# Causal attention over a tile's own key blocks, with the exponentials taken out of PSUM and three tiles in flight

## The diff under test

Tile i, the (i mod 8)-th of its batch element, computes scores, maximum, exponentials, turned blocks and products for its first (i mod 8)+1 key blocks only. The mask table becomes one 128 x 128 block, added in place in PSUM to the last block. The exponentials read PSUM and write S. The small vectors get four buffers and pT two. TensorE issues scores(i+2), turn(i+1), values(i); ScalarE exponent(i+2), then the copies of tile i+1; VectorE maximum(i+2), then the output of tile i-1. The copy of q goes from VectorE to ScalarE, and VectorE makes all four normalisations before it copies the values, which get a bank for each group.

```diff
--- before.py
+++ after.py
@@ -600,126 +600,155 @@
         q_mm, xv_mm, s_mm, s_turn, out_mm = signals("b_q_mm b_xv_mm b_s_mm b_s_turn b_out_mm")
-        exp1_out, pT1_out, QT_out, XV_out, S_out, nmx_out, rs_out, oadd_out = signals(
-            "b_exp_out b_pT_out b_QT_out b_XV_out b_S_out b_nmx_out b_rs_out b_add_out")
+        exp1_out, pT1_out, QT_out, XV_out, nmx_out, rs_out, oadd_out = signals(
+            "b_exp_out b_pT_out b_QT_out b_XV_out b_nmx_out b_rs_out b_add_out")
         def causal_attention():
             with ExitStack() as own:
                 def sl(name, *shape):
                     return own.enter_context(nc.sbuf_tensor("b_" + name, list(shape), F32))
                 wqk, wov = sl("wqk", P, D), sl("wov", P, D)
-                future = sl("future", P, 2 * L - P)
+                future = sl("future", P, P)
                 QT = sl("QT", P, NT * P)
                 XV = sl("XV", P, NT, D)
-                S, pT = sl("S", P, 2, L), sl("pT", P, L)
-                mx, nmx, sm, rs = (sl(n, P, 2) for n in ("mx", "nmx", "sm", "rs"))
+                S, pT = sl("S", P, 2, L), sl("pT", P, 2, L)
+                mx, nmx, sm, rs = (sl(n, P, 4) for n in ("mx", "nmx", "sm", "rs"))
                 load((wqk[:, :], t["b_wqk"]), (wov[:, :], t["b_wov"]), (future[:, :], t["b_future"]))
                 fence()
+                def blocks(i):
+                    return i % TB + 1
+                def halves(i):
+                    return [(0, min(4, blocks(i)))] + ([(4, blocks(i))] if blocks(i) > 4 else [])
+                def turns(i):
+                    return sum(len(halves(j)) for j in range(i))
                 def pe():
                     def scores(i):
                         bank = 2 * (i % 2)
                         if i >= 2:
-                            te.wait_ge(S_out, i - 1)
-                        for n in range(2):
-                            at = A_WIN + (i // TB) * L + n * 512
-                            m = te.matmul(PS[:, bank + n, :], QT[:, i * P:(i + 1) * P], XNT[:, at:at + 512], start=True, stop=True)
+                            te.wait_ge(exp1_out, i - 1)
+                        for n, (lo, hi) in enumerate(halves(i)):
+                            at = A_WIN + (i // TB) * L + lo * P
+                            m = te.matmul(PS[:, bank + n, 0:(hi - lo) * P], QT[:, i * P:(i + 1) * P], XNT[:, at:at + (hi - lo) * P],
+                                          start=True, stop=True)
                         m.then_inc(s_mm)
+                    def turn(i):
+                        te.wait_ge(exp1_out, i + 1)
+                        for n, (lo, hi) in enumerate(halves(i)):
+                            if i >= 1:
+                                te.wait_ge(pT1_out, turns(i))
+                            for c in range(lo, hi):
+                                m = te.transpose(PS[:, 4 + n, (c - lo) * P:(c - lo + 1) * P], S[:, i % 2, c * P:(c + 1) * P], ident[:, :])
+                            m.then_inc(s_turn)
                     def values(i):
-                        par = i % 2
-                        te.wait_ge(exp1_out, i + 1)
-                        for n in range(2):
-                            if i >= 1:
-                                te.wait_ge(pT1_out, 2 * (i - 1) + n + 1)
-                            for j in range(4):
-                                c = 4 * n + j
-                                m = te.transpose(PS[:, 4 + n, j * P:(j + 1) * P], S[:, par, c * P:(c + 1) * P], ident[:, :])
-                            m.then_inc(s_turn)
                         if i >= 2:
                             te.wait_ge(oadd_out, i - 1)
-                        for n in range(2):
-                            te.wait_ge(pT1_out, 2 * i + n + 1)
-                            for c in range(4 * n, 4 * n + 4):
-                                m = te.matmul(PS[:, 6 + par, 0:D], pT[:, c * P:(c + 1) * P], XV[:, (i // TB) * TB + c, :],
-                                              start=(c == 0), stop=(c == TB - 1))
-                            m.then_inc(out_mm)
-                    for g in range(NG):
-                        par = g % 2
-                        norm_turn(g, xn4[:, par, :, :])
+                        for n, (lo, hi) in enumerate(halves(i)):
+                            te.wait_ge(pT1_out, turns(i) + n + 1)
+                            for c in range(lo, hi):
+                                m = te.matmul(PS[:, 6 + i % 2, 0:D], pT[:, i % 2, c * P:(c + 1) * P], XV[:, (i // TB) * TB + c, :],
+                                              start=(c == 0), stop=(c == blocks(i) - 1))
+                        m.then_inc(out_mm)
+                    for g in range(NG):
+                        norm_turn(g, xn4[:, g % 2, :, :])
                         te.wait_ge(xT_out, g + 1)
                         if g >= 2:
                             te.wait_ge(QT_out, g - 1)
-                            te.wait_ge(XV_out, g - 1)
-                        te.matmul(PS[:, 1 + par, :], wqk[:, :], kept_T(g), start=True, stop=True).then_inc(q_mm)
+                        te.matmul(PS[:, 1 + g % 2, :], wqk[:, :], kept_T(g), start=True, stop=True).then_inc(q_mm)
                         for j in range(4):
                             at = A_WIN + (4 * g + j) * P
-                            m = te.matmul(PS[:, 3 + par, j * D:(j + 1) * D], XNT[:, at:at + P], wov[:, :], start=True, stop=True)
+                            m = te.matmul(PS[:, 3 + g, j * D:(j + 1) * D], XNT[:, at:at + P], wov[:, :], start=True, stop=True)
                         m.then_inc(xv_mm)
                     te.wait_ge(QT_out, NG)
                     te.wait_ge(XV_out, NG)
                     scores(0)
+                    scores(1)
+                    turn(0)
                     for i in range(NT):
+                        if i + 2 < NT:
+                            scores(i + 2)
                         if i + 1 < NT:
-                            scores(i + 1)
+                            turn(i + 1)
                         values(i)
                 def act():
                     def exponent(i):
-                        par = i % 2
+                        width, par, k = blocks(i) * P, i % 2, i % 4
                         ac.wait_ge(nmx_out, i + 1)
                         if i >= 2:
-                            ac.wait_ge(rs_out, i - 1)
-                        ac.activation(S[:, par, :], S[:, par, :], ACT.Exp, bias=nmx[:, par:par + 1],
-                                      accum_out=sm[:, par:par + 1]).then_inc(exp1_out)
+                            ac.wait_ge(s_turn, turns(i - 1))
+                        if i >= 4:
+                            ac.wait_ge(rs_out, i - 3)
+                        ac.activation(S[:, par, 0:width], flat(2 * par, 2 * par + 2)[:, 0:width], ACT.Exp, bias=nmx[:, k:k + 1],
+                                      accum_out=sm[:, k:k + 1]).then_inc(exp1_out)
+                    def turned(i):
+                        for n, (lo, hi) in enumerate(halves(i)):
+                            ac.wait_ge(s_turn, turns(i) + n + 1)
+                            if i >= 2:
+                                ac.wait_ge(out_mm, i - 1)
+                            ac.copy(pT[:, i % 2, lo * P:hi * P], PS[:, 4 + n, 0:(hi - lo) * P]).then_inc(pT1_out)
                     for g in range(NG):
                         norm_copy(g, kept_T(g))
+                        ac.wait_ge(q_mm, g + 1)
+                        ac.copy(QT[:, g * 512:(g + 1) * 512], PS[:, 1 + g % 2, :]).then_inc(QT_out)
                     exponent(0)
+                    exponent(1)
+                    turned(0)
                     for i in range(NT):
+                        if i + 2 < NT:
+                            exponent(i + 2)
                         if i + 1 < NT:
-                            exponent(i + 1)
-                        for n in range(2):
-                            ac.wait_ge(s_turn, 2 * i + n + 1)
-                            if i >= 1:
-                                ac.wait_ge(out_mm, 2 * (i - 1) + n + 1)
-                            ac.copy(pT[:, n * 512:(n + 1) * 512], PS[:, 4 + n, :]).then_inc(pT1_out)
+                            turned(i + 1)
                 def dve():
-                    def scores(i):
-                        par, k = i % 2, i % TB
+                    def maximum(i):
+                        par, k, width = i % 2, i % 4, blocks(i) * P
+                        seen = flat(2 * par, 2 * par + 2)
+                        last = seen[:, width - P:width]
                         ve.wait_ge(s_mm, i + 1)
-                        if i >= 2:
-                            ve.wait_ge(s_turn, 2 * (i - 1))
-                        ve.tensor_tensor(S[:, par, :], flat(2 * par, 2 * par + 2), future[:, L - P - k * P:2 * L - P - k * P], ALU.add).then_inc(S_out)
-                        ve.wait_ge(S_out, i + 1)
```

(45 more changed lines are left out.)

## The computation

```python
def _L0_attn_b_ref(x, wqk, wov):
    b, n, d = x.shape                                   # 2, 1024, 128
    mask = jnp.triu(jnp.full((n, n), -jnp.inf, dtype=x.dtype), k=1)
    q = jnp.einsum('bnd,de->bne', x, wqk)
    scores = jnp.einsum('bne,bme->bnm', q, x) + mask
    attn = jax.nn.softmax(scores, axis=-1)
    ctx = jnp.einsum('bnm,bmd->bnd', attn, x)
    return jnp.einsum('bnd,de->bne', ctx, wov)
...
x = x + _L0_attn_b_ref(_layernorm(x, axis=-1), L0_attn_b_wqk, L0_attn_b_wov)
```

## Where the time went without the edit

| what | value |
|---|---|
| median of three runs | 4630.66 us |
| profiled execution, its own time | 4626.41 us |
| its span | 4625.1 us |
| granted TensorE clock, mean | 0.923 |
| TensorE busy | 3912.4 us (85%) |
| VectorE busy | 3275.4 us (71%) |
| ScalarE busy | 2524.5 us (55%) |
| GpSimd busy | 2493.8 us (54%) |
| one tile of the loop (602 to 610 us): maximum on VectorE | 1.22 us |
| the same tile: read of the sum on ScalarE, after the exponential | 0.19 us |
| the same tile: eight turns on TensorE | 1.04 us |
| turns of normalisation groups 1 and 2 begin at | 507.77 and 516.55 us |

### Profiler output for the unedited kernel

One profiled execution on the slowest core, in us unless ns is written; L12 is line 12 of the kernel. 1 busy time (PEld: TensorE's weight loads), 2 busy tenths in 40 slices (PEclk: granted clock), 3 DMA queues, 4 the chain that ended last, 5 costly groups with the idle time before them and its releaser, 6 DMA issues. The chain is left out here.

```text
span 4625.1 us, 159303 instructions
## 1 busy us (share of the span) xinstructions
PE 3912.4 (85%) x67048; PEld 2719.8 (59%) x67048; DVE 3275.4 (71%) x6709; ACT 2524.5 (55%) x4765; POOL 2493.8 (54%) x2057
## 2 busy tenths in 40 slices
PE   6868566628999999999999943699999999999996
PEld 3435344415666666666666632466666666666764
DVE  6749526857777777777777726777777777777773
ACT  2323222205676766667667620466666676676664
POOL 2211001117767667676766700676676767667662
PEclk8869787969999999999999965799999999999998
DMA  0010000003333233333222210232333333233222
GB/s 14 1 32 1 10 1 31 5 18 83 82 83 91 67 90 81 82 87 83 78 73 71 71 29 0 74 91 70 86 80 83 87 83 84 67 92 82 70 68 53
DMA packets 307781, 281.44 MB, mean 61 GB/s; under 512 B 158840, under 2 KB 205568, under 8 KB 307072
## 3 DMA queue, kind: packets, MB, share of 16 engines
q1 hardware_dynamic: 307072, 271.25, 23.0%
HBM read 56.14 MB, written 1.05 MB: 12 GB/s over the span
## 5 line engine op out<-in xcount | busy, mean ns | idle before, releaser
L1346 ACT ACTIVATE l_sq<-PS 128x512 f32<-128x512 f32 x384 | 225.8, 595 | 198.4 <-PE PS L1199 161.1
L1346 ACT ACTIVATE m_sq<-PS 128x512 f32<-128x512 f32 x384 | 225.7, 595 | 198.1 <-PE PS L1199 159.3
L124 POOL TENSOR_TENSOR rstd<-rstd,minus_half 128x4 f32<-128x4 f32 x40 | 41.8, 1044 | 518.7 <-DVE rstd L120 518.7
L1611 POOL TENSOR_TENSOR m_Pm<-m_Pm,m_rs 128x1024 f32<-128x1024 f32 x96 | 182.7, 1903 | 236.2 <-DVE m_rs L1483 236.2
L1611 POOL TENSOR_TENSOR l_Pm<-l_Pm,l_rs 128x1024 f32<-128x1024 f32 x96 | 182.8, 1904 | 235.1 <-DVE l_rs L1483 235.1
L1470 DVE TENSOR_TENSOR m_QR<-PS,m_rot 128x512 f32<-128x512 f32 x192 | 131.8, 687 | 164.8 <-ACT m_sq L1346 164.7
L1470 DVE TENSOR_TENSOR l_QR<-PS,l_rot 128x512 f32<-128x512 f32 x192 | 131.8, 687 | 163.5 <-ACT l_sq L1346 163.5
L1501 DVE TENSOR_TENSOR XN<-PS,XN 128x128 f32<-128x128 f32 x192 | 56.2, 292 | 265.0 <-PE PS L1251 264.9
L1606 POOL TENSOR_TENSOR m_QR<-m_QR,m_UQ 128x1024 f32<-128x1024 f32 x96 | 227.8, 2373 | 24.0 <-DVE m_UQ L1473 24.0
L1606 POOL TENSOR_TENSOR l_QR<-l_QR,l_UQ 128x1024 f32<-128x1024 f32 x96 | 227.7, 2372 | 23.8 <-DVE l_UQ L1473 23.8
L1606 POOL TENSOR_TENSOR m_KR<-m_KR,m_UK 128x1024 f32<-128x1024 f32 x96 | 226.8, 2362 | 0.2 <-DVE m_UK L1473 0.2
(11 more groups left out here) (387 smaller groups left out, 11907.7 us busy)
## 6 DMA issues: line engine op xcount, KB each, us to landing
l_V<-l_Vt SPq DMA_DIRECT2D x576, 128.0 KB
m_V<-m_Vt SPq DMA_DIRECT2D x576, 128.0 KB
l_V<-l_Vt SPq DMA_DIRECT2D x384, 64.0 KB
m_V<-m_Vt SPq DMA_DIRECT2D x384, 64.0 KB
l_wqkv<-l_wqkv_dram SPq DMA_DIRECT2D x72, 128.0 KB, 2.4
m_wqkv<-l_wqkv_dram SPq DMA_DIRECT2D x72, 128.0 KB, 2.4
l_rot<-l_rot_dram SPq DMA_DIRECT2D x24, 256.0 KB, 3.6
m_rot<-l_rot_dram SPq DMA_DIRECT2D x24, 256.0 KB, 3.6
```

The costliest lines, as they stand in the source:

```text
L124: gp.tensor_tensor(rstd[:, g % 2, :], rstd[:, g % 2, :], minus_half[:, 0:4], ALU.pow).then_inc(rstd_out)
L1346: ac.activation(sq[:, c, b * 512:(b + 1) * 512], PS[:, 2 * c + b, :], ACT.Square).then_inc(sq_out)
L1611: gp.tensor_tensor(pm, pm, over(rs[:, :], 2, [P, 16, 2 * LW]), ALU.mult).then_inc(pn_out)
```

## On the chip

The edit saved 2.5% of the run time.

The changed kernel takes 4512.64 us, the median of four runs (4504.73 to 4523.47), against 4629.9 us for the kernel before (four runs, 4624.55 to 4635.63). The ratio is 0.9749 with a 95% interval of 0.9735 to 0.9763: 117 us less. The profiled execution took 4523.47 us, its span is 4522.2 us.

A forecast was written before the change was run, and what follows sets the result against it. The prediction held that neither TensorE nor VectorE filled the tile loop, whose steps stood in one row. Savings of 95 us (loop), 9 (normalisation) and 3 (mask load) sum to 107, giving 4524 us, range 4507 to 4545.

The forecast's parts named there:

- the steps of a tile stood in one row: Tile loop before: scores, add, maximum, exponentials, copies and value products follow one another, so a tile takes 8.3 to 10 us.
- some low clock in the narrow tiles: Changed tile loop: an allowance for TensorE at the low clock, included in the estimated 3.4 us per tile.
- 3.4 us per tile: Changed tile loop: estimated average time of a tile, 55 us in all, before filling and draining.
- 4 us to fill and drain: Changed tile loop: time added to the 55 us of tiles, making a loop of 59 us instead of 154.
- 2.8 us of TensorE work per tile: Changed tile loop: TensorE's average need per tile at the high clock, with widths cut to 4.5/8 on average.
- the chain over two tiles: Changed tile loop: scores through values span two tiles, about 4.6 us for a full tile, 1.3 us for the narrowest.
- full tile of 4.9 us: Changed tile loop: TensorE's need for a full tile at the high clock, summed as 1.88+1.04+2.02.
- decoupling the normalisation groups: Before the loop: groups 8.5 us apart come down to 5 to 6 us, about 9 us saved.
- the smaller mask table: Load at the stage's start: the table falls from 0.98 MB to 64 KB, about 3 us saved.
- The way to a slower kernel: Whole loop and following mixture at the low clock, mixture adding up to 82 us: 4638 us; chance of slower 0.01.

## Afterwards

### Why the prediction was right, and which of its terms were mis-sized

All loop times and clocks in one table; idle is the loop less TensorE's busy time. The old order issues scores and exponentials one tile ahead of the turn, copies and products; the new order issues them two ahead, and turn and copies one ahead. Full width is eight key blocks for every tile; the wide add covers 1024 keys, the short add 128.

| loop | us | TensorE busy | idle | clock |
|---|---|---|---|---|
| before | 153.0 | 96.8 | 56.2 | 0.84 |
| old order, full width, wide add, all in PSUM | 152.5 | 96.6 | 55.9 | 0.84 |
| old order, full width, short add | 122.9 | 81.0 | 41.9 | 0.94 |
| old order, own key blocks, short add | 95.3 | 61.0 | 34.3 | 0.79 |
| new order, full width, wide add | 82.9 | 73.7 | 9.2 | 0.98 |
| new order, full width, short add | 74.1 | 70.8 | 3.3 | 1.00 |
| new order, own key blocks, short add (the changed kernel) | 49.1 | 41.9 | 7.2 | 1.00 |

**The main cause.** The order with three tiles in flight is the largest part of the gain: put in alone it shortened the loop from 152.5 to 82.9 us (one execution each), 70 of the 104 us that the loop lost. It needs the second pT, since the copies of one tile are made while the products of another read theirs; the loop of 152.5 us has that buffer too, and is no shorter for it than the 153.0 of before. The short masked add on top brought 8.8 us (82.9 to 74.1), the limit to each tile's own key blocks 25.0 us (74.1 to 49.1). The sizes hang on what they are added to: taken away last, from the finished kernel, the order is worth 46 us (95.3 against 49.1); in the old order the short add is worth 30 us and the narrow tiles 28.

**That the steps of a tile stood in one row: right.** The prediction said that scores, add, maximum, exponentials, copies and value products followed one another, and that the new order ends this. The link is the order on ScalarE. In the round before, TensorE's turns began at 602.64 us and lasted 1.04 us, but ScalarE copied them only at 606.69, behind the exponentials of the next tile, which waited for that tile's add and maximum until 605.54. So TensorE waited 3.72 us for the copies in nearly every round, and 2.77 us where the add was short. With the new order its value products follow the turns at once, and the loop's idle time falls from 56 us to 9 with nothing else changed.

**The low clock was taken as a side matter: mis-sized.** The prediction left room for "some low clock in the narrow tiles" and took durations at the high clock for the rest. In the changed kernel all four quarters of the loop show 1.00, the narrow tiles too. And the clock was part of the cost before: the same 448 TensorE instructions took 96.8 us at a granted 0.84 and 70.8 us at 1.00. The kernel before shows the same groups at both levels, the high one (2.4 GHz) and the low one (1.2 GHz):

```profile
602.64 1.04 PE L637 MATMUL PS<-ident,b_S 128*128 128x128 f32 x8
...
607.39 2.02 PE L644 MATMUL PS<-b_XV,b_pT 128*128 128x128 f32 x16 [3.72 <-ACT b_pT L687]
609.25 1.88 PE L626 MATMUL PS<-XNT,b_QT 128*128 128x512 f32 x4
610.97 1.04 PE L637 MATMUL PS<-ident,b_S 128*128 128x128 f32 x8
...
615.73 3.61 PE L644 MATMUL PS<-b_XV,b_pT 128*128 128x128 f32 x16 [3.72 <-ACT b_pT L687]
```

The round that starts at 607.39 us kept TensorE busy for 4.62 us, all at the high level; 16 of them would be 74 us. So an estimated 23 of the 26 us are time at the low level, and the other 3 come from value products that start before the duration of the turns ahead has run out (4.38 us per round in the new order). The remaining parts of the 104 us are 29 us of matmul work left out (70.8 to 41.9) and 49 us of idle time (56.2 to 7.2). With full tiles the clock went with the wait in each round: at 3.7 us it was 0.84, at 2.8 us 0.94, where only the length of the add differed, and with hardly any wait 1.00. The Trainium skill, "TensorE: Matmul & The Clock Gate", section "HAM oscillation — how this bites in real kernels", describes a loop whose wait for a transfer in every round makes the array start slow again each time, and advises a loop order in which it stays busy. The traces here agree in the main, with the clock at 0.84 before and 1.00 after the reordering, though the wait here is for ScalarE and not every round started slow: after the same 3.72 us the value products took 2.02 us once and 3.61 us in the next round.

**3.4 us per tile: mis-sized.** The prediction put the loop at 3.4 us per tile, 55 us, and 4 us to fill and drain. Measured were 49.1/16 = 3.07 us with fill and drain in it, where the prediction had 59/16 = 3.7. Its 2.8 us of TensorE work per tile, 45 us in all, measured 41.9; the 14 us that it set above them, for some low clock, the chain over two tiles, fill and drain, measured 7.2. Its full tile of 4.9 us was the sum 1.88 + 1.04 + 2.02 of three groups; at full width the rounds came 4.38 us apart, since each group starts before the duration of the one ahead has ended. The chain from scores to value products over two tiles, which it set at 4.6 us per full tile, was not the bound either, since the rounds were shorter than that. In sum the loop saved 104 us, not 95.

**The head and the load.** The prediction gave 9 us to decoupling the normalisation groups and 3 us to the smaller mask table. Measured were 12.3 and 3.1. With the old head alone put back it took 35.1 us, so the cause is the one named; its three parts (VectorE's order, the copy of q, the banks) were undone together. The load of 3.1 us is the mask table: in both kernels with the large table put back, VectorE began 7.1 and 7.2 us after the first load was issued. The normalisation groups were 5.3 us apart while the clock was low (first turns at 505.16, 510.52 and 515.83 us), as predicted, but then the clock rose and the last came 3.4 us later.

**The other side.** The way to a slower kernel, the loop and the mixture stage after it at the low clock, did not come about: the loop shows 1.00 and the mixture 0.85 over 219.7 us where it had 0.86 over 221.3.

Of the sum, 107 us were predicted and 119.4 measured in the stage; the 12 us between them are the clock and the overlap in the loop (9 us) and the head (3 us). For the kernel 4524 us were predicted and 4512.64 measured, a miss of 11 us that lies inside the range of 4507 to 4545. The runs of one kernel differ by as much.

### What to carry to other kernels

- Before cutting work, look at which engine waits for a result of the same tile. Here the copies of a tile stood behind the next tile's exponentials on ScalarE. When they are made a round ahead, the consumer stops waiting; that was 70 of 104 us, with no work left out at all.
- A wait on TensorE is paid for twice when it brings the clock down: 0.93 us less of VectorE's time per tile saved 1.9 us of the loop per tile in the old order, and only 0.55 in the new one. Read the granted clock of the stretch before pricing its matmuls, and ask what it will be afterwards.
- For the bound of a pipelined engine take the distance between starts in a dense stretch; the durations of its groups add up to too much (4.87 against 4.38 us here).

### What was not expected of the hardware

- The old order with narrow tiles ran at a lower clock (0.79) than with full ones (0.94). Its waits for the copies were no longer in the main (0.8 to 2.9 us by the width of the tiles, the last round left out, against 2.8), while there was less work between them. Whether that sets the clock was not tried.
- An add in place in PSUM, with the wide mask put back, took the same 1.23 us for 128x1024 as the add from PSUM to SBUF before, and exponentials read from PSUM took 1.11 us against 1.15 from SBUF: where the scores stay made no difference that the loop shows (152.5 against 153.0 us).
- The stages that the change does not touch varied by 16 us between two profiled executions, with the same instruction counts on TensorE. What makes them vary was not tried and stays open.
